# Three-layer FFN / masked-linear / FFN kernel: transposing the normalised rows by DMA at the layer changes

**Profiler page.** One profiled execution on the slowest core, in us unless ns is written; L12 is line 12 of the kernel. 1 busy time (PEld: TensorE's weight loads), 2 busy tenths in 40 slices (PEclk: granted clock), 3 DMA queues, 4 the chain that ended last, 5 costly groups with the idle time before them and its releaser, 6 DMA issues.

```text
span 1528.7 us, 20253 instructions; the slowest of 8 cores (1521.6 to 1528.7 us)
## 1 busy us (share of the span) xinstructions
PE 1398.9 (92%) x6777; PEld 654.7 (43%) x6912; DVE 1042.4 (68%) x1346; ACT 165.6 (11%) x157; POOL 546.9 (36%) x712
## 2 busy tenths in 40 slices
PE   0387899999999989999999999998899999999998
PEld 0243334444444445444444444445434444444443
DVE  2778999879878896545455455567886665666663
ACT  1533100000000046200000000016600000000000
POOL 1033443244334433323432432443344334324422
PEclk9998999999999999999999999999999999999999
DMA  9832455545545447765555555595363442443442
GB/s 245 271 118 82 126 148 149 146 144 147 150 141 154 136 110 117 112 98 84 84 76 84 84 78 84 84 153 116 107 177 85 145 140 82 145 145 94 127 138 76
DMA packets 100324, 190.24 MB, mean 124 GB/s; under 512 B 11264, under 2 KB 12416, under 8 KB 100224
## 3 DMA queue, kind: packets, MB, share of 16 engines
q0 software_dynamic: 71424, 130.06, 38.9%
q10 hardware_dynamic: 16128, 33.56, 7.1%
q1 hardware_dynamic: 12672, 25.34, 5.4%
HBM read 176.19 MB, written 16.91 MB: 126 GB/s over the span
## 4 chain that ended last, share of the span: by engine, by line
PE 77%; DVE 11%; issue 6%; ACTq 2%; DMA 2%; ACT 2%; DVEq 1%; POOLq 0%
PE ps L357 74%; DVE ring L405 5%; DVE stats L425 3%; PE psT L337 2%; ACTq L218 2%; ACT xnb L241 1%; DMA ring<-wl 1%; DVE R L419 1%; DVE ring L408 1%; DMA ring<-ql 1%; DVE xnT L454 1%; DVE mv L442 0%; DVE R L417 0%; ACT std L229 0%; DVE istd L446 0%
## 5 line engine op out<-in xcount | busy, mean ns | idle before, releaser
L357 PE MATMUL ps<-ring,xnT 128*128 128x512 bf16 x6009 | 1350.7, 383 | 30.3 <-DVE ring L408 11.3
L357 PEld LDWEIGHTS ps<-ring,xnT 128*128 128x128 bf16 x6144 | 601.5, 99 | 751.2 <-issue 58.4
L291 POOL DMA_DIRECT2D ring<-ql x320 | 174.7, 547 | 641.3 <-PE ps L357 621.7
L408 DVE TENSOR_TENSOR ring<-ring,U 128x1024 bf16<-128x1024 bf16 x320 | 314.9, 984 | 33.7 <-DVE ring L405 0.5
L405 DVE TENSOR_TENSOR ring<-ring,U 128x1024 bf16<-128x1024 bf16 x320 | 261.7, 818 | 99.3 <-DMA ring<-ql 98.9
L399 DVE TENSOR_TENSOR ring<-ring,U 128x1024 bf16<-128x1024 bf16 x160 | 173.6, 1094 | 156.1 <-DMA ring<-wl 155.8
L303 POOL TENSOR_TENSOR R<-R,bias 128x512 f32<-128x512 f32 x192 | 248.7, 1296 | 8.2 <-POOL bias L299 4.5
L291 POOL DMA_DIRECT2D ring<-wl x160 | 87.1, 544 | 305.1 <-PE ps L357 302.9
L337 PE MATMUL psT<-idn_sb,xnb 128*128 128x128 bf16 x768 | 66.8, 240 | 94.5 <-ACT xnb L241 65.3
L425 DVE BATCH_NORM_STATS2 stats<-R 128x6 f32<-128x512 f32 x192 | 127.1, 683 | 14.8 <-DMA R<-x_in 14.8
L419 DVE SCALAR_TENSOR_TENSOR R<-ps,R 128x512 f32<-128x512 f32 x128 | 78.6, 680 | 78.1 <-PE ps L357 78.1
(11 more groups left out here) (8 smaller groups left out, 5.1 us busy)
## 6 DMA issues: line engine op xcount, KB each, us to landing
ring<-ql POOLq DMA_DIRECT2D x320, 256.0 KB, 2.7
ring<-wl POOLq DMA_DIRECT2D x160, 256.0 KB, 4.2
mb<-mask ACTq DMA_DIRECT2D x64, 256.0 KB, 2.9
R<-x_in ACTq DMA_DIRECT2D x16, 512.0 KB, 36.2
R<-x_in SPq DMA_DIRECT2D x16, 512.0 KB, 38.5
y<-R SPq DMA_DIRECT2D x32, 256.0 KB, 2.9
y<-R ACTq DMA_DIRECT2D x32, 256.0 KB, 3.3
bias<-fb SPq DMA_DIRECT2D x20, 256.0 KB, 4.3
```

The lines of the kernel that those rows point to most:

```text
L291: g.dma_start(out=ring[s % RING][:], in_=src[16 * og + s % 16]).then_inc(sW[s % RING], 16)
L357: ins = t_.matmul(ps[:, 512 * t:512 * (t + 1)], xnT[:, D * t + 128 * kt:D * t + 128 * (kt + 1)], ring[s % RING][:, 512 * kk:512 * (kk + 1) ...
L408: v.tensor_tensor(w3, w3, bass.AP(U[og % 2], 512, [[1024, 128], [0, 2], [1, 512]]), ALU.add).then_inc(vPrep, 1)
```

**Starting point.**

| | before |
|---|---|
| time, median of 3 (lowest to highest) | 1530.05 us (1529.67 to 1530.62) |
| the profiled execution: time, span of its slowest core | 1530.28 us, 1528.7 us |
| TensorE busy (matmuls and transposes) | 1398.9 us (92%) |
| of it transposes (768) | 66.8 us |
| VectorE busy | 1042.4 us (68%), of it copies to xnT 33.0 us |
| ScalarE busy | 165.6 us (11%), of it applies 117.1 us, copies to xnT 48.4 us |
| GpSimd busy | 546.9 us (36%) |
| mean granted TensorE clock of the slowest core | 0.984 |

**Task.**

```python
def _layernorm(x, axis=-1, eps=1e-5):
    m = jnp.mean(x, axis=axis, keepdims=True)
    v = jnp.var(x, axis=axis, keepdims=True)
    return (x - m) / jnp.sqrt(v + eps)

# ffn(x):  w = qweight * scales + scaled_zeros  (one scale and zero per 128 columns); x @ w.T + bias
# attn(x): w = weight, with each 32x32 block zeroed whose mask is all zero;           x @ w.T + bias
x = x + 0.5 * ffn(_layernorm(x))      # x: 8192 tokens x 4096, all weights 4096 x 4096
x = x +       attn(_layernorm(x))
x = x + 0.5 * ffn(_layernorm(x))
```

**Modification.** For layer norms 2 to 5 a tile is normalised in eighths (128 x 512) instead of quarters, into four buffers instead of two (the same bytes). The SP queue then sends each eighth with a transposing DMA from `xnb` straight into xnT, four 128 x 128 blocks at a time; a semaphore per buffer tells that it has landed. ScalarE writes a buffer again after that, and the first pass of the next layer waits for the same semaphores. TensorE's transposes into PSUM and the copies out of it fall away for these norms. Norms 0 and 1, at the start, are done as before.

```diff
-    xnb = [E(nc.sbuf_tensor(f"xnb{i}", [128, 1024], BF16)) for i in range(2)]
+    xnb = E(nc.sbuf_tensor("xnb", [128, 2048], BF16))
...
+    sT = [sem(f"sT{i}") for i in range(4)]
...
+    def eighth(ln, n):
+
+        N = 32 * (ln - 2) + n
+        return 4 * (ln % 2) + n // 8, n % 8, n % 4, N // 4
...
@@ sync_prog
+            if p in LN_IN:
+                ln = LN_IN[p]
+                for n in range(32):
+                    t, k, b, use = eighth(ln, n)
+                    if k == 0:
+                        s.wait_ge(tTile, before(p, t))
+                    s.wait_ge(aApp, 32 * (ln - 1) + n + 1)
+                    s.dma_start_transpose(
+                        out=xnT[:, D * t + 512 * k:D * t + 512 * (k + 1)].rearrange(
+                            "p (m c) -> p m c", c=128),
+                        in_=xnb[:, 512 * b:512 * (b + 1)]).then_inc(sT[b], 16)
...
@@ act_prog
+        def apply_eighth(ln, n):
+            t, k, b, use = eighth(ln, n)
+            if n == 0:
+                a.wait_ge(vNmi, fin_no(ln, 0) + 1)
+            if ln == 2 and n == 0:
+                a.wait_ge(sBmS, 16)
+                a.wait_ge(vRed, 64)
+            if use:
+                a.wait_ge(sT[b], 16 * use)
+            a.activation(xnb[:, 512 * b:512 * (b + 1)], res(t, 512 * k, 512), AF.Identity,
+                         bias=nmi[:, t:t + 1], scale=istd[:, t:t + 1]).then_inc(aApp, 1)
...
         for ln in range(2, 6):
             deviation(ln, A if ln % 2 == 0 else B)
-            normalise(ln)
+            for n in range(32):
+                apply_eighth(ln, n)
...
@@ pool_prog
-            g.wait_ge(aApp, 16 * (2 * layer + t // 4) + 4 * (t % 4) + 4)
+            ln = 2 * layer + t // 4
+            g.wait_ge(aApp, 16 * ln + 4 * (t % 4) + 4 if ln < 2 else 32 * (ln - 1) + 8 * (t % 4) + 8)
...
@@ pe_prog
-                    if p == min(q for q in range(NP) if PASSES[q][0] == layer and t in PASSES[q][2]):
+                    if layer and p in (FIRST[layer, 0], LAST[layer, 0]):
+                        for b in range(4):
+                            t_.wait_ge(sT[b], 16 * (eighth(ln, 8 * (t % 4) + 4 + b)[3] + 1))
+                    if layer == 0 and p in (0, 2):
...
-                if p in LN_IN:
-                    for n in range(16):
-                        if min(15, n + 3) == j:
-                            transposes(LN_IN[p], n)
...
@@ dve_prog
-                if ln is not None and j % 2 == 0 and 8 <= j < 20:
-                    copy_out(ln, j - 7)
-            if ln is not None:
-                copy_out(ln, 13)
-                copy_out(ln, 15)
```

More of the change, by code:

```diff
@@ L188, in sync_prog @@
                 s.wait_ge(vBm, 1)
-                s.dma_start(out=bass.AP(bm_d, 0, [[512, 128], [1, 512]]), in_=xnb[0][:, 0:512]
+                s.dma_start(out=bass.AP(bm_d, 0, [[512, 128], [1, 512]]), in_=xnb[:, 0:512]
                             ).then_inc(sBmS, 16)
@@ L237, in apply @@
                 a.wait_ge(tTr, N - 1)
[L238 to L241, removed]
+            a.activation(xnb[:, 1024 * (N % 2):1024 * (N % 2 + 1)], res(t, 1024 * k, 1024), AF.Identity,
                          bias=nmi[:, t:t + 1], scale=istd[:, t:t + 1]).then_inc(aApp, 1)
@@ L331, in transposes @@
                 t_.wait_ge(done, xt_val(ln, n) - 3)
-            elif ln >= 2:
-                p = [q for q in LN_IN if LN_IN[q] == ln][0]
-                t_.wait_ge(vEv, before(p, b))
             t_.wait_ge(aApp, N + 1)
@@ L337, in transposes @@
                 ins = t_.transpose(psT[:, 1024 * b + 128 * m:1024 * b + 128 * (m + 1)],
-                                   xnb[N % 2][:, 128 * m:128 * (m + 1)], idn_sb[:])
+                                   xnb[:, 1024 * (N % 2) + 128 * m:1024 * (N % 2) + 128 * (m + 1)], idn_sb[:])
             ins.then_inc(tTr, 1)
@@ L444, in finish @@
             if ln >= 2:
-                v.wait_ge(aApp, 16 * (ln - 1))
+                v.wait_ge(aApp, 16 * (ln - 1) if ln < 4 else 32 * (ln - 2))
             v.reciprocal(istd[:, t0:t0 + nt], std[:, t0:t0 + nt]).then_inc(vIs, 1)
@@ L469, in block_mask @@
             v.wait_ge(vRed, 64)
-            v.tensor_single_scalar(xnb[0][:, 0:512].rearrange("p (a j c) -> p a j c", a=4, j=4),
+            v.tensor_single_scalar(xnb[:, 0:512].rearrange("p (a j c) -> p a j c", a=4, j=4),
                                    bass.AP(bmraw, 0, [[128, 128], [32, 4], [0, 4], [1, 32]]),
```

**After the run.** Run time went up by 5.0%.

The changed kernel takes 1607.41 us (median of three, 1604.41 to 1641.95) against 1530.05 us: slower, ratio 1.0495, 95% interval 1.0465 to 1.0526. In some executions, the one of 1641.95 us here, the cores of a die run at a lower clock; they are left out of every ratio and difference. The rows of after come from experiment 4, the same kernel once more: an execution of 1603.35 us, span 1601.8 us on core 3.

The account below looks back on a forecast made before the run. The prediction took the layer changes as the bound, where TensorE waits for normalised rows: 3 and 1 us more for the transfers plus 6 us for restarts make 10 us, so 1540 us, range 1497 to 1620.

Parts of the forecast that it names:

- the path: At both layer changes TensorE is held by the norms' chain of apply, transpose and copy: 75 and 77 us before.
- The work taken off TensorE, ScalarE and VectorE: At the layer changes, 512 transposes leave TensorE and 64 copies leave ScalarE and VectorE; 64 transfers replace them at each change.
- the forecast's sum: Over both layer changes: 3 us and 1 us more for the transfers, 6 us for TensorE starting slowly; 10 us, 1540 us.
- a step of the ring: Four-buffer transfers at each layer change: 1.16 us each; 64 and a last landing take 78 us.
- the landing: Transposing transfer at the layer changes: estimated 4.0 us, against 2.9 for a plain store and 4.2 for slab loads.
- restarts: TensorE, idle until a norm has landed, starts slowly: two at each layer change, 3 us added a change.
- The way to the other side: Transfers at the layer changes land in 2.9 us, 0.89 us apart; kernel near 1504 us; chance of faster 0.41.
- The forecast's slow tail: At the layer changes, transfers 2 us apart give about 1640 us; no chance of its own, slower overall 0.50.

Follow-up runs that it names:

- experiment 4: The changed kernel run again, nothing altered, beside the kernel before, for a second time and a second trace: 1608.67 us (mean of 1603.35 and 1613.99).

**Why the prediction was wrong.**

**What was forecast and came.** Forecast was a kernel slower by 10 us; the measured one is slower by 76. The direction came, at a stated chance of one half, and the time lies inside the range (1497 to 1620) only because the range is wide. The norms do sit on the path: the pass after each layer change starts when the last transfer has landed, and the stretches up to it grew by 59 and 18 us. The work taken off TensorE, ScalarE and VectorE did not decide the time, as the forecast's sum had it.

**The main cause.** The transposing transfers collide with the loads of weight slabs in the DMA engines, above all with those of the masked layer (`wl`). With the slab loads beside the four norms cut to an eighth of their columns, the changed kernel took 1552.46 us instead of 1605.9, a difference of 53 us; the same cut in the kernel before moved it by a ratio of 0.9994, within its uncertainty (0.9977 to 1.0012). The longest norm took 73.57 us, against 42 us where the loads are cut. In the 48 us in which 16 slabs came in beside it, the two queues' shares of the DMA engines add to 127%, and only 14 of its 32 transfers were issued, one each 3.4 us.

**The second cause.** A transposing transfer occupies the issuing SP queue for 1.19 us, one each 1.29 us. So the 32 of a norm take about 42 us even with the engines half empty, and two norms 84 us, where the whole stretch from the first apply to the pass that needs the last row took 75 to 78 us before. With the cut loads that stretch took 90 us at both changes, which is 28 us more than before in all, and the kernel was 22 us slower (ratio 1.0145). With the bytes of each transfer halved as well, the norm kept its 42 us. No run made the issue cheaper and left the transposing in place, so that the issue makes these 22 us is read from the chain of work, which runs through it, and from this sum.

**The step that failed** is the size of a step of the ring, the time from one transfer to the next through the four buffers. The forecast had (landing + apply) / 4 = (4.0 + 0.65) / 4 = 1.16 us, with the landing a constant between two rows of plain DMAs. The measured mean, over the four norms' time on the SP queue, is 222.3 us / 128 = 1.74 us: 2.02 at the first change, 1.45 at the second. Put into the forecast's own sum, 64 such steps and a landing of 2.4 us make 132 and 95 us, 57 and 18 more than before, together 75 before anything for restarts. So the path was right and the term mis-sized, in two ways:

- The formula had no term for issue. Undisturbed landings took 2.4 us and an apply 0.81 (the forecast had 0.65), so the ring alone would have allowed a step of 0.80 us. There the issue at 1.29 us, not the four buffers, set the pace. With plain copies in the same ring, which cost the queue 0.465 us each and bring fewer packets, the kernel took 1534.02 us.
- The landing is no constant. It went from 2.4 to 20.6 us as the engines filled. The trace of before already held this: the 16 wl slabs took 74.7% of the DMA engines in 40 us, 30 us of engine time. A forecast that added 4 MB of transfers to that stretch should have asked for the room first.

**The way to the other side** (a transfer lands like the plain store, in 2.9 us, and the kernel ends near 1504 us) failed for the same reason. By the median its condition held, at 2.8 us, and the kernel still took 1605.9 us, since neither the issue nor the long landings show in a median. Plain copies landed in 2.0 us when alone, and yet that kernel took 1534 us: its norms needed 33 to 36 us, and 45 beside 16 wl slabs, not 30. The forecast's slow tail, 2 us a step and about 1640 us, had the step of the first change right (2.02) and that of the second too long (1.45).

**The restarts of TensorE** had been put at 3 us a change. Two matmuls between two waits took 1.01 us, and in those 12 us (590 to 602 us) the granted clock was 0.50, 1.2 GHz, the lower of its two levels; TensorE had been busy for 2.3 us from 574 to 602 us. The pass after it ran its 130 matmuls in 31.06 us, at the pace of before (65 in 16.09). The stretches before that pass already hold the whole loss (77.6 us, where the two profiled executions differ by 73.1), so hardly any of it is left for the restarts, which no run isolated.

**Two prices that were not asked for.** The page "DMA: Bandwidth & Descriptors" of the Trainium skill, in "Latency and other measured facts", gives transposing DMAs an effective 261 GB/s with a non-contiguous middle dimension and 350 to 400 in the contiguous case; for 128 KB that is 0.50 us, or 0.33 to 0.37, by estimate. The measurement differs: here the engines were taken for about 0.65 us a transfer, and a transfer came each 1.29 us. The page "VectorE: DVE Perf Modes" of the Trainium skill, in "The three transpose paths", lists 1309 ns for a 128 x 128 block by DMA. The step here, 1.29 us, is close to that number, but it is no price per block: transfers of two and of four blocks had the same step.

**What to carry to other kernels.**

Before work moves to DMA, add up engine time in the very stretch it moves to: the share that the loads there already take, plus the transfers' own. Where the sum came near the whole here (40 and 51 us of engine time beside 42 us of issue), both sides were delayed, to 58 and 74 us, and the median time to landing did not show it. A ring of transfers has three floors, not two: buffers over landing time, the producer, and the issue on the queue; with a price of issue that was the same for two blocks and four, fewer and larger transfers would be the first thing to try, where the engines have room. That was not tried, and no run shows the price beyond four blocks.

**What was not expected of the hardware.**

- The issue of a transposing DMA holds the SP queue 1.19 us in the median, that of a plain one of the same bytes 0.465 us. It is the same for two 128 x 128 blocks as for four. Where the engines were full a single issue took up to 6.2 us.
- A transposing transfer of 128 KB took about 0.65 us of all 16 engines, a plain copy of it 0.37 (11 copies at 45.7% of 9 us), with 544 packets against 144.
- Mixed with the wl slab loads, the packets of 32 transfers took 51.7% of 75 us, 39 us of all engines, where alone they take 21, and those of the slabs 37 us where they took 30. Part of it is waiting, since the shares add to 127% while the slabs come in. Engine time measured apart was a lower bound here.
